# Writing out the seam between two attentions: the last two line-attention iterations and the first two of the latent attention in one order

**Profiler page.** One profiled execution on the slowest core, in us unless ns is written; L12 is line 12 of the kernel. 1 busy time (PEld: TensorE's weight loads), 2 busy tenths in 40 slices (PEclk: granted clock), 3 DMA queues, 4 the chain that ended last, 5 costly groups with the idle time before them and its releaser, 6 DMA issues.

```text
span 844.5 us, 14566 instructions
## 1 busy us (share of the span) xinstructions
PE 703.9 (83%) x5177; PEld 519.6 (62%) x5177; DVE 504.8 (60%) x1131; ACT 375.1 (44%) x602; POOL 240.2 (28%) x369
## 2 busy tenths in 40 slices
PE   2699999878899994678887669999898985599995
PEld 2688888655677772456655335565555653387773
DVE  1347776576688883666656232554454653488886
ACT  1112121433777761456567513444434433376662
POOL 6335341622000002344455441123322224000000
PEclk9999998999999997787789855999999998699998
DMA  8600000000000005000000000000000000000000
GB/s 270 230 0 2 0 0 1 1 1 1 1 0 1 1 1 199 2 1 2 1 0 0 1 1 1 2 2 2 0 0 0 0 2 1 1 0 13 7 13 19
DMA packets 6223, 16.41 MB, mean 19 GB/s; under 512 B 1360, under 2 KB 4256, under 8 KB 5024
## 3 DMA queue, kind: packets, MB, share of 16 engines
q1 hardware_dynamic: 4736, 7.98, 2.6%
q0 software_dynamic: 1440, 7.80, 2.6%
HBM read 14.80 MB, written 1.05 MB: 19 GB/s over the span
## 4 chain that ended last, share of the span: by engine, by line
issue 37%; PE 35%; DVE 18%; ACT 5%; POOL 3%; DVEq 0%; DMA 0%; ACTq 0%; POOLq 0%; SPq 0%
PE psum L1171 4%; PE psum L1423 3%; PE psum L1462 3%; PE psum L1545 3%; PE psum L1205 2%; PE psum L1424 2%; PE psum L1548 2%; ACT probs L670 2%; DVE head_max L1113 2%; PE psum L1474 2%; PE psum L1442 2%; DVE sum_inv L1088 1%; DVE reach L942 1%; DVE line_a L1040 1%; PE psum L1390 1%
## 5 line engine op out<-in xcount | busy, mean ns | idle before, releaser
L449 POOL TENSOR_TENSOR rstd<-var,half 128x2 f32<-128x2 f32 (+1 forms) x40 | 30.6, 764 | 344.8 <-DVE var L849 309.1
L516 POOL TENSOR_SCALAR_AFFINE_SELECT probs<-probs 128x512 f32<-128x512 f32 x128 | 82.3, 667 | 107.0 <-ACT probs L670 107.0
L670 ACT ACTIVATE probs<-psum 128x768 f32<-128x768 f32 x128 | 97.5, 810 | 17.5 <-PE psum L1447 13.8
L997 DVE TENSOR_TENSOR h_gated<-h_act,psum 128x1024 f32<-128x1024 f32 x64 | 78.1, 1220 | 34.3 <-ACT h_act L634 19.4
L682 ACT ACTIVATE packs<-psum 128x512 fp32r<-128x512 f32 x64 | 38.1, 599 | 106.5 <-PE psum L1424 106.5
L1004 DVE TENSOR_TENSOR h_lo<-h_gated,h_hi 128x1024 fp32r<-128x1024 f32 x64 | 78.1, 1220 | 2.0 <-ACT h_hi L643 1.8
L643 ACT ACTIVATE h_hi<-h_gated 128x1024 fp32r<-128x1024 f32 x64 | 68.1, 1063 | 22.1 <-PE psum L1348 21.1
L1112 DVE TENSOR_REDUCE head_max<-psum 128x2 f32<-128x256 f32 x64 | 27.0, 422 | 69.2 <-PE psum L1548 69.2
L438 POOL TENSOR_TENSOR prod<-qt,kt 128x256 f32<-128x256 f32 (+8 forms) x72 | 47.7, 697 | 35.3 <-PE psum L1171 28.2
L1346 PE MATMUL psum<-h_hi,down_hi 128*128 128x512 f32 x128 | 51.7, 404 | 5.2 <-DVE h_lo L1004 5.2
L1423 PE MATMUL psum<-qk_hi,rep 128*128 128x256 f32 x128 | 48.7, 393 | 8.0 <-DVE qk_lo L1081 7.3
(11 more groups left out here) (263 smaller groups left out, 1580.6 us busy)
## 6 DMA issues: line engine op xcount, KB each, us to landing
rep<-d_const POOLq DMA_DIRECT2D x1, 2048.0 KB, 8.5
up_hi<-d_w POOLq DMA_DIRECT2D x2, 1024.0 KB, 7.6
down_hi<-d_w POOLq DMA_DIRECT2D x2, 1024.0 KB, 9.5
w_up<-d_w SPq DMA_DIRECT2D x1, 1280.0 KB, 9.2
w_down<-d_w SPq DMA_DIRECT2D x1, 1280.0 KB, 9.7
w_up<-d_w SPq DMA_DIRECT2D x1, 1024.0 KB, 4.7
w_down<-d_w SPq DMA_DIRECT2D x1, 1024.0 KB, 6.8
d_out<-xn SPq DMA_DIRECT2D x8, 128.0 KB, 1.8
```

The costliest lines, as they stand in the source:

```text
L516: last = pool.affine_select(out=blocks, in_=blocks, compare_op=ALU.is_ge, fill=0.0, base=0, pattern=[[0, 4], [1, P]], channel_multiplier=-1)
L670: act.activation(probs[:, r % 2, 2 * pair:2 * pair + 2, :], psum[:, 2 + 2 * pair:4 + 2 * pair, 0:3 * P], ACT.Exp, scale=(LINE_SCALE, SCALE ...
L997: dve.tensor_tensor(h_gated[:, u % 2, :, :], h_act[:, u % 2, :, :], bank[2 + u % 2][:, None, :].to_broadcast([P, HC, W]), ALU.mult).then_i ...
```

**Old kernel.**

| | before |
|---|---|
| time, median of 3 runs | 846.55 us |
| the profiled execution's own time | 846.2 us |
| span of the profiled execution | 844.5 us |
| TensorE matmul busy | 703.9 us (83%) |
| VectorE busy | 504.8 us (60%) |
| ScalarE busy | 375.1 us (44%) |
| GpSimd busy | 240.2 us (28%) |
| granted TensorE clock, mean | 0.914 of full |
| chain that ended last | issue 37%, PE 35%, DVE 18%, ACT 5%, POOL 3% |

**Computes.**

```python
# line attention (third block)
bg = jnp.concatenate([x, x_prev], axis=-1)
q = _plucker_lines(q1, q2).transpose(0, 2, 1, 3)     # 16 heads, 6 components
k = _plucker_lines(k1, k2).transpose(0, 2, 1, 3)
logits = jnp.einsum('bhtc,bhsc->bhts', q, k @ _J6.T) * _SCALE
logits = jnp.where(causal[None, None], logits, -jnp.inf)
o = jnp.einsum('bhts,bhsd->bhtd', jax.nn.softmax(logits, axis=-1), v)
x = _layernorm(x + o @ Wo.T + bo)
...
# latent attention and experts (fourth block)
h = _rmsnorm(x, g1)
q = (h @ Wq).reshape(B, S, HEADS, hd)
c = h @ Wdkv
k, v = (c @ Wuk), (c @ Wuv)                          # by heads
a = jax.nn.softmax(jnp.where(causal, scores, -1e9), axis=-1)
x = x + jnp.einsum('bhqk,bkhd->bqhd', a, v).reshape(B, S, D) @ Wo
x = _layernorm(x + x_moe)                            # x = x + _moe(_rmsnorm(x, g2), ...)
```

**Modification.**

`pipelined` gets two arguments: `leave` drops that many iterations at the end, `skip` as many at the start. TensorE, VectorE and ScalarE drop the last two iterations of the line attention and the first two of the latent attention, and run the steps of both in one order that is written out. TensorE's wait for all of `ht` now stands behind these steps. The first quarter of the first `query_scores` waits for its own banks' last exponentials pair by pair. GpSimd subtracts the expert weights one expert at a time, in 16 instructions inside its latent pipeline.

```diff
-def pipelined(eng, steps, count=B):
+def pipelined(eng, steps, count=B, skip=0, leave=0):
...
-    for j in range(-ahead, 1):
+    for j in range(skip - ahead, 1):
...
-    for j in range(count - ahead, count):
+    for j in range(count - ahead, count - leave):
...
# GpSimd
-            low_weights(1)
+            def low_weights_of(u):
+                one = bass.ds(u, 1)
+                for raw, hi, lo in ((w_up, up_hi, up_lo[1]), (w_down, down_hi, down_lo[1])):
+                    pool.tensor_tensor(lo[:, one, :, :], raw[:, one, :, :], hi[:, one, :, :].bitcast(F32), ALU.subtract)\
+                        .then_inc(low_ready, 1)
...
-                             (lambda b: causal(b, 3, 1), 1), (low_hidden, 0)])
+                             (lambda b: causal(b, 3, 1), 1), (low_weights_of, 1), (low_hidden, 0)])
...
# ScalarE (line pipeline with leave=2, latent pipeline with skip=2)
+            sums_out(B - 2)
+            last_probabilities(0)
+            features_out(B - 2)
+            latent_out(0)
+            last_probabilities(1)
+            v_out_latent(0)
+            high_parts(0, 1)
+            last_probabilities(2)
+            pack_out(0, 0, 1)
+            pack_out(0, 1, 1)
+            last_probabilities(3)
+            to_features(B - 2, 2)
+
+            sums_out(B - 1)
+            pack_out(0, 2, 1)
+            features_out(B - 1)
+            pack_out(0, 3, 1)
+            latent_out(1)
+            v_out_latent(1)
+            high_parts(1, 1)
+            max_out(0)
+            to_features(B - 1, 2)
...
# VectorE (the same)
+            divide_rows(B - 2)
+            residual(B - 2, 2)
+            low_parts(0, 1)
+            moments(B - 2, 2)
+            scale_rows(B - 2, 2)
+
+            divide_rows(B - 1)
+            maxima(0, 0)
+            maxima(0, 1)
+            residual(B - 1, 2)
+            maxima(0, 2)
+            moments(B - 1, 2)
+            maxima(0, 3)
+            split_maxima(0)
+            scale_rows(B - 1, 2)
+            low_parts(1, 1)
...
# TensorE (the same)
-                    if r in (0, 2):
+                    if r == 0 and isinstance(b, int) and b == 0:
+                        pe.wait_ge(exp_done, 8 * n + pair + 1)
+                    elif r in (0, 2):
                         pe.wait_ge(exp_done, 8 * (n - 1) + r + pair + 7)
...
-            pe.wait_ge(ht_ready, B)
...
+            key_scores(B - 1, 0)
+            turn_heads(B - 2)
+            latent(0)
+            key_scores(B - 1, 1)
+            turn_divided(B - 2)
+            attend_ones(B - 1, 0)
+            from_latent(0)
+            line_output(B - 2)
+            key_scores(B - 1, 2)
+            attend_ones(B - 1, 1)
+            turn_sum(B - 2, 2)
+            pack(0, 0, 1)
+            pack(0, 1, 1)
+            key_scores(B - 1, 3)
+            attend_ones(B - 1, 2)
+            turn_rows(B - 2, 2)
+            attend_ones(B - 1, 3)
+
+            query_scores(0, 0)
+            turn_heads(B - 1)
+            pack(0, 2, 1)
+            query_scores(0, 1)
+            turn_divided(B - 1)
+            pack(0, 3, 1)
+            line_output(B - 1)
+            latent(1)
+            query_scores(0, 2)
+            turn_sum(B - 1, 2)
+            query_scores(0, 3)
+            from_latent(1)
+            turn_maxima(0)
+            turn_rows(B - 1, 2)
+
+            pe.wait_ge(ht_ready, B)
...
-            pe.wait_ge(low_ready, 4)
+            pe.wait_ge(low_ready, 2 + 2 * E)
```

More of the change, by code:

```diff
@@ L416, in load_high, with low_weights @@
                 pool.dma_start(down_hi[:, :, :, :].rearrange("p u c m -> p (u c m)"), d_down).then_inc(high_loaded, 16)
[L418 to L422, removed]
+            def low_weights():
+                for raw, hi, lo in ((w_up, up_hi, up_lo[0]), (w_down, down_hi, down_lo[0])):
+                    pool.tensor_tensor(lo[:, :, :, :], raw[:, SHARED:SHARED + E, :, :], hi[:, :, :, :].bitcast(F32),
                                        ALU.subtract).then_inc(low_ready, 1)
@@ L454, in early_low_weights @@
                     pool.wait_ge(high_loaded, 2 * 16)
-                    low_weights(0)
+                    low_weights()
             pipelined(pool, [(ln_scale, 0), (products, 3), (early_low_weights, 0)])
@@ L700, in _ @@
                       + both(2) + [(bind(pack_out, 0), 2), (bind(pack_out, 1), 2)] + both(3)
-                      + [(bind(pack_out, 2), 2), (bind(pack_out, 3), 2), (of_layer(to_features, 2), 0)])
+                      + [(bind(pack_out, 2), 2), (bind(pack_out, 3), 2), (of_layer(to_features, 2), 0)], leave=2)
             def latent_out(b):
@@ L729, in pack_out_1, with last_probabilities @@
                 return (lambda b: pack_out(b, r, 1), 2)
+            def last_probabilities(r):
+                probabilities(B - 1, r, 0)
+                probabilities(B - 1, r, 1)
+            sums_out(B - 2)
[19 more added lines that the diff above has]
+            to_features(B - 1, 2)
             pipelined(act, both(0, 1) + both(1, 1) + [pack_out_1(0), pack_out_1(1)] + both(2, 1)
                       + [pack_out_1(2)] + both(3, 1) + [(hidden_out, 0), pack_out_1(3), (latent_out, 3),
-                         (v_out_latent, 3), (of_layer(high_parts, 1), 3), (max_out, 2)])
+                         (v_out_latent, 3), (of_layer(high_parts, 1), 3), (max_out, 2)], skip=2)
             act.wait_ge(gap_ready, 1)
@@ L1103, in _ @@
                             (bind(newton, 0), 3), (of_layer(moments, 2), 0), (bind(newton, 1), 3),
-                            (of_layer(scale_rows, 2), 0), (bind(newton, 2), 3), (line_unit, 3)])
+                            (of_layer(scale_rows, 2), 0), (bind(newton, 2), 3), (line_unit, 3)], leave=2)
             def maxima(b, r):
@@ L1128, in logits_1 @@
                    .then_inc(logit_ready, 1)
+            divide_rows(B - 2)
[13 more added lines that the diff above has]
+            low_parts(1, 1)
             pipelined(dve, [(of_layer(divide, 1), 0), (of_layer(residual, 3), 0), (bind(maxima, 0), 2),
                             (of_layer(moments, 3), 0), (bind(maxima, 1), 2), (of_layer(scale_rows, 3), 0), (logits_1, 0), (bind(maxima, 2), 2),
-                            (bind(maxima, 3), 2), (split_maxima, 2), (of_layer(low_parts, 1), 3)])
+                            (bind(maxima, 3), 2), (split_maxima, 2), (of_layer(low_parts, 1), 3)], skip=2)
             dve.wait_ge(logit_ready, 2 * B)
@@ L1511, in _ @@
                            (bind(attend_ones, 2), 1), (bind(pack, 3), 2), (of_layer(turn_rows, 2), 0),
-                           (bind(attend_ones, 3), 1)])
+                           (bind(attend_ones, 3), 1)], leave=2)
             def latent(b):
@@ L1581, in _ @@
                            attend_1(2), (router_1, 0), (bind(query_scores, 2), 2), pack_1(3), (latent, 3),
-                           (bind(query_scores, 3), 2), (from_latent, 3), attend_1(3), (turn_maxima, 2)])
+                           (bind(query_scores, 3), 2), (from_latent, 3), attend_1(3), (turn_maxima, 2)], skip=2)
             turn_gates(2)
```

**Estimate beforehand.** No engine is full where the change acts; TensorE, VectorE and ScalarE hand one batch's chain to each other. The stretch falls from 50.9 to about 33 us (17.6 less), plus 1 us for clock: 846.5 - 18.6 = 828 us, range 821 to 836.

**Effect.** Faster: a run takes 2.7% less time than it did.

After the change the kernel takes 823.03 us (median of 4 runs, 820.52 to 829.80) against 847.85 us for the kernel before in the same comparison: a ratio of 0.9728, with a 95% interval of 0.9685 to 0.9772. That is 24.8 us less by the medians. The profiled execution took 820.52 us, with a span of 818.7 us.

A forecast was written before the change was run, and what follows sets the result against it.

The forecast's parts named there:

- The first block: First written-out block: latent batch 0's entry goes into gaps of a 13.3 us line attention iteration; 14 us allowed.
- The second block: Second written-out block: last line batch's tail woven with latent batch 0's query scores, 11.3 + 7 + 1 = 19.3 us.
- the tail of 11.3 us: End of the last line batch, woven with the first query scores; counted at its old length, 11.3 us.
- 7 us of VectorE's maxima: Query scores' maximum reductions, 8.8 us on VectorE, partly falling between the tail's steps; 7 us put on that chain.
- 1 us of waiting for the last features: Second written-out block: a wait for the last line batch's features, added to tail and maxima as 1 us.
- The subtractions in pieces: GpSimd's expert weight subtractions in 16 pieces between causal masks, where it has time to spare; counted as nothing.
- The clock: A TensorE that idles less may be granted more than half clock in the rewritten stretch; counted as 1 us.
- The feared rival: Woven queues wait at every step, half clock: second block some 37 us, stretch 51, time 847; chance within 1%: 0.05.

**Why the prediction was right in its sum and wrong in one step.**

**The main cause.** The change is worth about 20 us because two chains that each left the engines waiting, the end of the line attention and the start of the latent attention, now run in each other's waits. The stretch from the first scores of the last line batch to the first key scores of the latent attention fell from 50.9 to 30.8 us, with the same matmuls in it. With only the first of the two written-out blocks woven the stretch was 40.9 us and the kernel took 836.07 us in place of 823.03. So the first block gives 10.0 us of the stretch; the second, added to it, gives 10.1 us more and spares latent batch 0 another 3.0 us behind the stretch (29.79 against 26.80 us).

**The first block: right.** The prediction put the entry of latent batch 0 into the gaps of the last line scores and allowed 14 us; it took 13.40 us, where the scores alone took 13.34.

**The second block: right in kind, 1.9 us too long.** The prediction took the tail of 11.3 us (the last line batch from the turning of its sums to its features), 7 us of VectorE's maxima that fall into it, and 1 us of waiting for the last features, 19.3 us in all; the block took 17.42 us. The 1 us was counted twice: the 11.3 us already end behind a wait of 0.84 us for these features. The maxima hold the chain that ended last for 4.9 us and not 7, and the first query scores stand 1.4 us ahead of the tail, which the sum didn't have. VectorE is the pace of the second half of the block: from 485.06 to 491.71 us that chain runs through it nearly without a break, and the rows of the tail are scaled only behind the split of the maxima. In the first half TensorE and VectorE share the chain.

**The subtractions in pieces: wrong.** The prediction said that GpSimd has time to spare and counted nothing. Alone the pieces are worth nothing: the kernel before with its subtractions in pieces took 848.20 us against 848.57 us. But the woven order with the whole subtractions took 834.15 us, 11.1 us more than with the pieces (ratios to the kernel before of 0.9879 and 0.9728, whose intervals don't overlap). The price isn't a wait for GpSimd's result. While its two subtractions of 4.49 and 4.51 us ran, two VectorE instructions of 0.18 and 0.19 us that read and write SBUF lasted 3.70 and 4.37 us, and the tail stood behind them in VectorE's queue: the second block took 25.12 us in place of 17.42, and latent batch 0 behind it, more of it at half clock, 29.48 in place of 26.80. In the old order the subtractions lay over VectorE instructions that read PSUM and kept their 0.7 us, so at this place the trace before the change showed no price. Elsewhere it did: under a whole subtraction that ended at 160.26 us, a VectorE instruction of 0.17 us took 1.44 us and ended at 160.28 us. The prediction asked whether GpSimd had time; the step that was missing is which VectorE instructions would come to lie under it. The pieces were part of the change, so the gap didn't reach the forecast time; that is luck.

The Trainium skill, on the page "SBUF — State Buffer", section "Who interferes with whom", states that VectorE and GpSimd share a port pair that one of them takes for a whole instruction, while the other waits in full: this meets a VectorE instruction in a two-port mode, which a tensor_scalar from SBUF to SBUF can enter when its operands allow it, and one with two SBUF inputs under a GpSimd instruction that reads SBUF, but on this chip never a tensor_reduce. The trace agrees: the held instructions, a tensor_scalar and a tensor_tensor with two SBUF inputs, ended within 0.1 us of the subtractions' ends (495.89 and 500.38 against 495.85 and 500.32 us), and a reduction under the first kept its 0.68 us. In which mode the tensor_scalar ran isn't seen in the trace.

**The clock: counted as 1 us, measured otherwise.** Behind the stretch nothing of it shows: latent batch 0 took 26.80 us in place of 27.11, at the same 0.88 of the full clock. Inside the stretch the clock did more: in the old order it was 0.50 (1.2 GHz) from the start of the tail to the end, 37.5 us, and after the change the second block had 0.88. With 36 spare matmuls in the waits of the old order, the tail and the latent entry behind it ran at full clock and took 14.0 us in place of 17.8, and the kernel took 839.75 us in place of 845.38. The clock fell again behind them. An estimate from these traces: the first half of the query scores took 4.87 us there at full clock in place of 6.79, and with the other 12.92 us scaled alike a full clock through the whole old stretch would have brought some 9.5 us of the 20.1. So the clock alone doesn't account for the gain, and the first block brought its 10.0 us while the tail and the query scores were still at 0.50 and 0.61. How much of the second block's 10.1 us passes through the clock stays open.

**The sum.** 828 us was forecast and 823.03 us measured. From the start of the stretch to the end the change brought 20.5 us (376.36 against 355.82 us by the two profiles), where 18.6 were forecast: 2.5 us more from the blocks, 0.5 us less for the clock. The remaining 4.3 us of the 24.8 between the medians aren't explained by the change: the profiled execution after it reached the stretch 5.3 us earlier through stages that are the same in both kernels, and over six traces that moment lay anywhere from 462.2 to 468.1 us. The 95% interval of the ratio reaches from 19.3 to 26.7 us, so 20.5 us lie within it. The feared rival, woven queues that wait for each other at every step at half clock for 37 us, didn't come; the nearest to it was the block with the whole subtractions, at 25.12 us.

**What to carry to other kernels.**

Where one pipelined stage drains and the next one fills, write the drain and the fill out in one order: each is a chain with idle engines beside it, and here two such blocks gave 20 us of 846. Before an engine that has "time to spare" gets or keeps a long instruction, look at which instructions of its neighbour will run under it: here 9 us of GpSimd cost nothing under VectorE instructions that read PSUM and 11 us under two short ones that stay in SBUF. Cutting the long instruction up and moving it behind them was one remedy; moving it whole wasn't tried. Here the long busy time of a short instruction was a wait that no list of waits showed; compare such a time with the same line elsewhere in the trace, before the change too.

**What the hardware showed that wasn't expected.**

- A VectorE instruction that was held by GpSimd is drawn as busy, not as idle: the same 33 instructions were busy for 19.80 us with the whole subtractions and for 12.11 us with the pieces, and the two held ones, 0.18 and 0.19 us elsewhere, stand there with 3.70 and 4.37 us and no wait before them.
- A TensorE that is busy by the profile needn't be granted the full clock. In the kernel before it was busy for 22.79 of 26.20 us from the latent entry to the first key scores, and the granted clock was 0.50 all the way; after the change it was busy for 12.74 of 17.42 us in the second block, at 0.88. Before the change that stretch followed a tail with TensorE busy for 4.83 of 11.34 us; after it, the block followed scores with 10.63 of 13.40 us.
- Traces of six kernels whose stages ahead of the seam are the same differ by up to 6.0 us in the moment when the seam, the stretch that the change rewrites, begins (462.17 to 468.14 us). So a change of this size is read from its own stretch rather than from the whole.
